# Row maxima per query half, tap steps spread over the head groups, and weight low parts and a bias moved on VectorE: a transformer layer on one core

## The chip, the core and the metric

The kernel runs as one program on one core of a Trainium2 chip. The metric is the device time of a launch in microseconds (us). The engines are PE (TensorE, matrix products), DVE (VectorE), ACT (ScalarE), POOL (GpSimd) and SP, whose queue issues most transfers. They run their own instruction lists side by side and meet through semaphores.

## What is computed

The input x is (2, 1024, 256). The program adds attention on the layer-normalized x, and then a layer of routed experts on the layer-normalized sum. The part of attention that the change touches:

```python
q = (x @ Wq).reshape(B, T, H, hd).transpose(0, 2, 1, 3)      # H = 16, hd = 16, T = 1024
attn = jnp.einsum('bhqd,bhkd->bhqk', q, k) * scale
kernels = jax.nn.softmax(kp.reshape(B, H, K1 * K2), axis=-1)  # 3x3, from the context, one per (b, h)
attn0 = jnp.where(mask, 0.0, attn)                            # causal
attn = lax.conv_general_dilated(attn0, kernels, padding 1, one group per head)
attn = jnp.where(mask, -jnp.inf, attn)
p = jax.nn.softmax(attn, axis=-1)
out = jnp.einsum('bhqk,bhkd->bhqd', p, v)
return out @ proj_W + proj_b
...
z = z + experts(rmsnorm(z))     # twice; 8 experts in 4 groups, the two best groups, the best expert of each
```

## The kernel before, in words

Block 1 makes projections, the context's 3x3 kernels and so on. Block 2 is attention, block 3 the output projection, the residual, the norms, the router and the experts.

**Block 2.** The 32 (batch, head) pairs are eight **head groups** of four heads (`NG`, `GH`); two groups share one **unit** u of 128 channels. Since the convolution over queries and keys is linear in q and k, DVE multiplies the query by its taps instead (`taps`, nine steps of 128x512 for a half of 512 queries: three `TENSOR_SCALAR` and six `SCALAR_TENSOR_TENSOR`, L1062 and L1068 of the profile); ACT rounds the result to the format of fast matmuls (`round_q`, qhi), DVE forms the rest (`low_parts`, qlo), SP writes both to DRAM and loads them back in the layout of a head (`load_kq1` into Q1, L766; `load_q2` into Q2, L778). The convolution at the causal edge needs a correction for a query's own key and its neighbour, the **diagonal scores**: POOL multiplies them out (`prepare`, ten operations a half), PE sums them with `sumsel` (item "diag", L952), and `own_terms` on POOL adds their share to the result.

A softmax takes two passes. First each query's maximum: PE makes scores from the high parts in chunks of up to 128x512, and DVE reduces each from a ring of three PSUM banks (item "max", L960 in PE, L1095 and L1099 in DVE). A group has 48 chunks: for each of its heads 4 for query tiles 0 to 3 (widths 128 to 512) and 8 for tiles 4 to 7. When all are done, `finish_max` combines and negates them (nm), PE transposes (item "turn_m", L965), DVE copies (mrow), and ACT's queue places them by one transfer as one more row of Q1 (`place_max`, L915), so that the second pass subtracts them within its matmul. Second pass: a group has 12 **slots** (`ITEMS`), 0 to 3 for query half 0 against key tiles 0 to 3 (widths 512, 384, 256, 128), 4 to 7 for half 1 against key tiles 4 to 7 (the same widths) and 8 to 11 for half 1 against key tiles 0 to 3. In a slot PE makes four heads' scores (L994, L995, mask L999), ACT takes exponentials (L898), PE multiplies by v (L1014).

`stage_ring` says in which slot of group g the maxima of group g+1 lie: six in each of slots 2 to 9, the whole of the diagonal products of a unit in slot 1 of an odd group, the turn in slot 10. In even groups 0, 2 and 4 DVE also makes both tap halves of the next unit, three steps in each of slots 0 to 2 and 6 to 8. PE puts scores and ring items in one written order; every engine follows its own. Before group 0 all of group 0's maxima, diagonal products and taps are made with nothing beside them.

**Block 3.** The weights of the experts come in as 16 pieces of 128x1024. ACT rounds each (L1782), and a **low part** (rest) is subtracted: the first ten on POOL (L1482), the last six on DVE at the end of its preparation. In the same time DVE goes through the first pass's steps: four residuals (L1915) each followed by the addition of the projection's bias (L1918; the bias row is a slice of vkeep), statistics, scaling by operations on 128x8 (L2108, L2109), eight scalings (L2114), and eight more (L2145); PE transposes and makes router logits, DVE routes, POOL gathers rows, and the first hidden product of an expert (L1720) waits for the low parts and for `xTlo`.

## Time and profile before

| | |
|---|---|
| median of 3 runs | 1100.94 us (1093.5 to 1101.89) |
| the profiled execution | 1094.08 us, its span 1092.3 us |
| mean granted clock of PE | 0.856 |
| busy share of PE, DVE, ACT, POOL | 82%, 59%, 39%, 38% |
| block 2's first maxima to its first scores | 150.7 to 183.7 us |
| groups 0, 1 to 6, 7 | 183.7 to 248.0, to 571.3, to 606.5 us |
| start of block 3 to the first hidden product | 606.5 to 696.2 us |

Each number of a stage is a stretch of the profiled execution. The granted clock is a share of full speed: 1.00 is 2.4 GHz and 0.50 is 1.2 GHz; a mean between them says for how much of a stretch either held. A stretch in which PE is busy nearly throughout ends later when the clock is lower; one in which it is not ends with the chain that PE waits for.

### The profile page before, as it was taken

What the parts mean: (1) busy time and instruction counts of PE and PEld (TensorE: products, weight loads), DVE (VectorE), ACT (ScalarE), POOL (GpSimd) and SP (SyncE); (2) the same over time, 40 slices, a digit from 0 to 9 for tenths busy, and PEclk for the clock granted to TensorE, in tenths of its full rate; (3) what the DMA queues carried; (4) which work ended last, traced back from release to release, by engine and by line L of the source; (5) the groups of instructions that cost most, each with busy time, mean ns of one, the idle gap of its engine ahead of it and who ended that gap; (6) DMA issues with size and microseconds to landing.
All of it is one profiled execution on the core that took longest, in us unless ns stands there. A gap on an engine that the chain in (4) does not pass through costs nothing. (4 is left out here: it accounts for less than half of the span.)

```text
span 1092.3 us, 17124 instructions
## 1 busy us (share of the span) xinstructions
PE 899.4 (82%) x5320; PEld 661.0 (61%) x5320; DVE 639.5 (59%) x1690; ACT 421.2 (39%) x739; POOL 410.4 (38%) x421
## 2 busy tenths in 40 slices
PE   4768347999999999999999503598999999999992
PEld 2456135556555565556555303488888888888892
DVE  6951576593848485948460294664746466475434
ACT  0423101333432443343446323245446446544441
POOL 6111373442061405240110260335465454647541
PEclk8777755678967898889999855699999999999997
DMA  7061162037253715471610662122134114414524
GB/s 270 17 175 36 63 181 70 29 115 195 54 150 130 201 51 146 145 201 52 175 49 11 225 252 77 35 88 98 54 122 141 59 69 141 140 55 142 172 69 135
DMA packets 84798, 125.36 MB, mean 115 GB/s; under 512 B 26468, under 2 KB 56935, under 8 KB 84583
## 3 DMA queue, kind: packets, MB, share of 16 engines
q1 hardware_dynamic: 75494, 99.96, 30.4%
q0 software_dynamic: 8832, 24.13, 6.5%
q8 instruction: 52, 0.85, 0.3%
q14 instruction: 36, 0.29, 0.1%
q10 hardware_dynamic: 384, 0.13, 0.0%
HBM read 82.62 MB, written 41.44 MB: 114 GB/s over the span
## 5 line engine op out<-in xcount | busy, mean ns | idle before, releaser
L898 ACT ACTIVATE Pt<-spair 128x1024 f32<-128x1024 f32 (+1 forms) x192 | 155.0, 812 | 250.7 <-PE spair L999 194.6
L960 PE MATMUL ring<-K,Q 96*128 96x512 f32 (+2 forms) x356 | 152.4, 459 | 42.1 <-DMA Q<-q_parts_scratch 35.9
L1095 DVE CUSTOM_DVE_ANT_0 ring<-ring,max_mask 128x512 f32<-128x512 f32 (+3 forms) x268 | 135.1, 526 | 76.0 <-PE ring L960 75.0
L994 PE MATMUL spair<-Q,K 97*128 97x512 f32 (+3 forms) x384 | 158.0, 411 | 4.9 <-DMA Q<-mrow 2.6
L995 PE MATMUL spair<-Q,K 96*128 96x512 f32 (+3 forms) x384 | 144.5, 376 | 0.0
L1612 POOL DMA_INDIRECT y_tokens<-yo,y_row x92 | 97.5, 1060 | 118.4 <-ACT yo L1816 106.5
L960 PEld LDWEIGHTS ring<-K,Q 96*128 96x128 f32 x356 | 76.3, 228 | 90.4 <-DVE mx L1095 35.9
L1604 POOL DMA_INDIRECT xd<-x_tokens,x_row x92 | 101.7, 1106 | 69.0 <-DVE x_row L2065 42.1
L2181 DVE TENSOR_TENSOR xTlo<-xb,xThi 128x256 fp32r<-128x256 f32 x92 | 39.0, 424 | 150.1 <-ACT xThi L1847 149.6
L994 PEld LDWEIGHTS spair<-Q,K 97*128 97x128 f32 x384 | 83.1, 216 | 31.6 <-ACT Pt L898 14.8
L1835 ACT ACTIVATE h<-hb 128x512 f32<-128x512 f32 x92 | 55.0, 598 | 106.7 <-PE hb L1720 106.7
L1014 PE MATMUL pv<-Pt,vaug 128*32 128x512 f32 (+3 forms) x768 | 92.2, 556 | 0.9
L995 PEld LDWEIGHTS spair<-Q,K 96*128 96x128 f32 x384 | 82.3, 214 | 5.3
L864 POOL TENSOR_TENSOR esum<-e 128x32 f32<-128x32 f32 x8 | 2.0, 252 | 206.2 <-ACT e L909 206.0
L1720 PE MATMUL hb<-w1hi,xThi 128*128 x184 | 61.4, 415 | 21.2 <-DVE xTlo L2181 18.5
L1099 DVE TENSOR_REDUCE mx<-ring 128x1 f32<-128x512 f32 x88 | 60.5, 688 | 24.2 <-PE ring L960 23.6
L999 PE MATMUL spair<-mask_k,identb 128*128 128x130 bf16 (+2 forms) x288 | 70.8, 246 | 0.0
L1742 PE MATMUL yb<-w2hi,hThi 128*128 x368 | 67.1, 304 | 1.8 <-ACT yo L1816 0.9
L2176 DVE TENSOR_TENSOR hTlo<-tb,hThi 128x512 fp32r<-128x512 f32 x92 | 63.6, 691 | 8.3 <-ACT hThi L1841 3.6
L1816 ACT COPY yo<-yb 128x256 f32<-128x256 f32 x92 | 34.4, 374 | 80.3 <-PE yb L1742 79.7
L1742 PE MATMUL yb<-w2lo,hThi 128*128 x368 | 59.0, 283 | 0.0
L1720 PE MATMUL hb<-w1hi,xTlo 128*128 x184 | 58.9, 402 | 0.0
(325 smaller groups left out, 1724.5 us busy)
## 6 DMA issues: line engine op xcount, KB each, us to landing
K<-k_parts_scratch SPq DMA_DIRECT2D x64, 192.0 KB, 4.5
Q<-q_parts_scratch SPq DMA_DIRECT2D x64, 192.0 KB, 5.3
Q<-q_parts_scratch SPq DMA_DIRECT2D x128, 96.0 KB, 2.7
yg<-y_tokens SPq DMA_DIRECT2D x32, 256.0 KB
q_parts_scratch<-qhi SPq DMA_DIRECT2D x8, 768.0 KB, 3.7
q_parts_scratch<-qlo SPq DMA_DIRECT2D x8, 768.0 KB, 4.1
w1lo<-in_w1T SPq DMA_DIRECT2D x8, 512.0 KB, 9.0
w2lo<-in_w2T SPq DMA_DIRECT2D x8, 512.0 KB, 9.7
```

The lines of the kernel that those rows point to most:

```text
L898: nc.scalar.activation(Pt[:, n % 2, 2 * pair:2 * pair + 2, off:QB], spair[pair][:, :, off:QB], ACT.Exp).then_inc(p_ready, 1)
L960: last = nc.tensor.matmul(bank[:, 0:hi - lo], Q1[0:MROW, slot, qt * P:(qt + 1) * P], K[0:MROW, slot, lo:hi], start=True, stop=True)
L994: nc.tensor.matmul(bank[:, o:QB], K[:, slot, keys], Q1[:, slot, q0:q1], start=True, stop=False)
L995: last = nc.tensor.matmul(bank[:, o:QB], K[0:MROW, slot, keys], Q2[:, qb, h, o:QB], start=False, stop=not masked)
L999: last = nc.tensor.matmul(bank[:, a:b_], identb[:], mask_k[:, ma - kt * P:mb - kt * P], start=False, stop=True)
L1014: last = nc.tensor.matmul(pv[32 * h:32 * h + 32, off:QB], vaug[:, c0:c0 + 32], Pt[:, n % 2, h, off:QB], start=(kt == FIRST_KT[qb]), stop=( ...
L1095: nc.vector.tensor_tensor_reduce(bank[:, 0:width], bank[:, 0:width], max_mask[:, QB - diag:QB - diag + width], 1.0, -BIG, ALU.add, ALU.max ...
L1604: pool.indirect_dma_start(xd[:, n % XB, :], None, xs_d[ph % B], at, bounds_check=T - 1).then_inc(xd_in[n % XB], 16)
L1612: pool.indirect_dma_start(ys_d[ph % B], at, yo[:, n % SL, :], None, bounds_check=2 * T + NTILE * P - 1).then_inc(y_out[n % SL], 16)
L1720: last = nc.tensor.matmul(hb[n % 2][:], xT[a][:, n % 2, c * P:(c + 1) * P], w1[b_][:, c, bass.ds(at, F)], start=(m == 0), stop=(m == 3 * D ...
L1742: last = nc.tensor.matmul(yb[:], hT[a][:, n % 2, f * P:(f + 1) * P], w2[b_][:, f, bass.ds(at, D)], start=(m == 0), stop=(m == 3 * FC - 1))
L2176: eng.tensor_tensor(hT[1][:, n % 2, :], tb[n % 2][:], hT[0][:, n % 2, :].bitcast(F32), ALU.subtract).then_inc(hlo_done, 1)
```

## The change

Block 2:
- The maxima of a group are made per query half. LOW is the 16 chunks of tiles 0 to 3, HIGH the 32 of tiles 4 to 7. Each half has its own negation, transpose, mrow and placing. Of the next group, LOW lies in slots 3 to 6, its turn in slot 9; 26 of HIGH in slots 7 to 11; the last six in slots 0 and 1 of the group itself, with the turn in slot 2. PE waits for the row of half 0 at slot 0 and for that of half 1 at slot 4.
- Before group 0 stand only its 16 LOW chunks, half of the diagonal products, and 12 of HIGH; the other 20 and the second half lie in slots 0 to 2, the turn in slot 3.
- A placing is four transfers of 1x4x128 (one head each) where a group's was one.
- Diagonal products come in halves, in slots 3 and 4 of odd groups.
- Tap halves 2 and 3 lie in group 0, three steps a slot as before, and halves 4, 5, 6 and 7 in groups 1, 2, 3 and 4, with one or two steps a slot in slots 0 to 6.
- The first query loads (`load_q1`) are split in low and high columns; SP's order changes. The taps of half 1 go to own3, oT and ao, no longer to Pt, and `own_terms(g)` runs in group g, behind its second turn.

Block 3: all 16 low parts are on DVE, ten behind L2145 at side tile 12 (ahead of the readout of the logits), two at tile 13, four at the end. The projection's bias is added to z ahead of the residuals (`add_bias`).

DVE at the start of block 2, before:

```order
L1068 SCALAR_TENSOR_TENSOR qf<-qT,kerP,q2b 128x512
L1062 TENSOR_SCALAR Pt<-qT,kerP 128x512 x3
L1078 TENSOR_TENSOR qlo<-qf,qhi 128x1536
L1068 SCALAR_TENSOR_TENSOR Pt<-qT,kerP,Pt 128x512 x6
L1078 TENSOR_TENSOR qlo<-Pt,qhi 128x1536
L1095 ISA ring,mx<-ring,max_mask 128x128
L1095 ISA mx 128x1
L1095 ISA ring,mx<-ring,max_mask 128x256
```

and after (L1119 and L1125 are the taps, L1135 low parts, L1155 a masked maximum; the second piece is the end of the LOW chunks):

```order
L1125 SCALAR_TENSOR_TENSOR own<-qT,kerP,ao 128x512
L1135 TENSOR_TENSOR qlo<-qf,qhi 128x1536
L1155 ISA ring,mx<-ring,max_mask 128x128
...
L1155 ISA ring,mx<-ring,max_mask 128x512
L1155 ISA mx 128x1
L1195 TENSOR_TENSOR mx<-mx,d 128x4x4 x2
L1198 TENSOR_SCALAR nm<-mx 128x16
L1164 COPY mrow<-ring 16x128
L1135 TENSOR_TENSOR qlo<-own,qhi 128x1536
L1155 ISA ring,mx<-ring,max_mask 128x512
L1155 ISA mx 128x1
```

The low parts of half 1 moved behind the turn of half 0; twelve HIGH chunks follow them.

PE in slots 2 and 3 of group 2, before (L994 to L999 scores and mask, L960 maxima of group 3, L1014 products with v):

```order
L1014 MATMUL pv<-Pt,vaug 32x384 x4
L960 MATMUL ring<-K,Q 128x512
L960 MATMUL ring<-K,Q 128x128
L994 MATMUL spair<-Q,K 128x128
L995 MATMUL spair<-Q,K 128x128
L999 MATMUL spair<-mask_k,identb 128x128
L960 MATMUL ring<-K,Q 128x512
L994 MATMUL spair<-Q,K 128x128
L995 MATMUL spair<-Q,K 128x128
L999 MATMUL spair<-mask_k,identb 128x128
L960 MATMUL ring<-K,Q 128x256
```

and after (L1051 to L1056 are scores and mask, L1071 products with v, L1023 the turn, L1028 the output's transposes, L1018 maxima of group 3):

```order
L1052 MATMUL spair<-Q,K 128x256
L1056 MATMUL spair<-mask_k,identb 128x130
L1071 MATMUL pv<-Pt,vaug 32x384 x4
L1023 MATMUL ring<-ident,nm 16x128
L1051 MATMUL spair<-Q,K 128x128
L1052 MATMUL spair<-Q,K 128x128
L1056 MATMUL spair<-mask_k,identb 128x128
L1028 MATMUL ring<-ident,oT 128x128 x4
L1051 MATMUL spair<-Q,K 128x128
L1052 MATMUL spair<-Q,K 128x128
L1056 MATMUL spair<-mask_k,identb 128x128
L1018 MATMUL ring<-K,Q 128x128
```

The turn of the group's own half 1 stands between slots 2 and 3, and the next group's maxima begin in slot 3. On ACT's queue its placing stands between two slots' exponentials, after:

```order
L946 ACTIVATE Pt<-spair 128x2x384 x2
L946 ACTIVATE Pt<-spair 128x2x256 x2
L966 DMA Q<-mrow 1x4x128 x4
L959 ACTIVATE e<-e 128x64
L946 ACTIVATE Pt<-spair 128x2x128 x2
L946 ACTIVATE Pt<-spair 128x1024 x2
```

where before this place held the exponentials alone, and a placing stood only behind the last slot:

```order
L898 ACTIVATE Pt<-spair 128x1024 x6
L889 CAST qhi<-qf 128x1536
L898 ACTIVATE Pt<-spair 128x1024 x2
L915 DMA Q<-mrow 1x32x128
L909 ACTIVATE e<-e 128x64
L898 ACTIVATE Pt<-spair 128x1024 x2
```

DVE in block 3 between the last scaling and the logits, before:

```order
L2145 SCALAR_TENSOR_TENSOR xn<-z,sd,vkeep 128x256 x8
L1945 COPY lg<-misc 128x96
L1949 TENSOR_REDUCE mm<-lg 128x8
L1950 TENSOR_REDUCE mm<-lg 128x8x4
L1951 TENSOR_TENSOR lg<-lg,mm 128x8x4
L1952 TENSOR_TENSOR lg<-lg,mm 128x8x8
```

and after, with the end of its preparation as a second piece:

```order
L2238 SCALAR_TENSOR_TENSOR xn<-z,sd,vkeep 128x256 x8
L1557 TENSOR_TENSOR w1lo<-w1lo,w1hi 128x1024 x8
L1557 TENSOR_TENSOR w2lo<-w2lo,w2hi 128x1024 x2
L2034 COPY lg<-misc 128x96
L2038 TENSOR_REDUCE mm<-lg 128x8
L2039 TENSOR_REDUCE mm<-lg 128x8x4
...
L2161 TENSOR_REDUCE wt<-scratch 128x8
L1557 TENSOR_TENSOR w2lo<-w2lo,w2hi 128x1024 x4
L2274 TENSOR_TENSOR xTlo<-xb,xThi 128x256 x2
```

Low parts now stand ahead of the logits' readout (L2034), and four, not six, at the end.

The diff, cut to its core:

```diff
+LOW = [(h, qt, 0) for h in range(GH) for qt in range(HQ)]
+HIGH = [(h, qt, c) for h in range(GH) for qt in range(HQ, TB) for c in range(2)]
+SPLIT = {0: 12}
+LOW_AT, HIGH_AT = (4, 4, 4, 4), (6, 5, 5, 5, 5)
+FINISH_LOW = 8
+TAP_HALVES = {0: (2, 3), 1: (4,), 2: (5,), 3: (6,), 4: (7,)}
+TAP_STEPS = {0: (0, 1), 1: (2, 3), 2: (4,), 3: (5,), 4: (6,), 5: (7,), 6: (8,)}
...
+            if g < 0:
+                low = [("max", 0, c) for c in LOW]
+                out += [(0, it) for it in low[:-HQ] + [("diag", 0, 0)] + low[-HQ:]]
+                out += [(1, ("turn", 0, 0))]
+                out += [(1, ("max", 0, c)) for c in HIGH[:split_of(0)]]
+                return out
+            left = HIGH[split_of(g):]
+            first = finish_high_at(g)
+            per = -(-len(left) // first)
+            out += [(n // per, ("max", g, c)) for n, c in enumerate(left)]
+            if g == 0:
+                out.append((1, ("diag", 0, 1)))
             if g >= 1:
                 out.append((3, ("out", g - 1, 1)))
+            if nxt < NG:
+                if nxt % 2 == 0:
+                    out += [(3 + half, ("diag", nxt // 2, half)) for half in range(2)]
+                out += spread(3, LOW_AT, [("max", nxt, c) for c in LOW])
+                out.append((FINISH_LOW + 1, ("turn", nxt, 0)))
+            out.append((FINISH_LOW, ("out", g, 0)))
+            if nxt < NG:
+                out += spread(3 + len(LOW_AT), HIGH_AT, [("max", nxt, c) for c in HIGH[:sum(HIGH_AT)]])
+            out.append((first, ("turn", g, 1)))
             return sorted(out, key=lambda a: a[0])
 
...
+            def load_q1(g, h, cols, done):
+
+                u, r = g // 2, HD * (GH * (g % 2) + h)
+                for part in range(2):
+                    sp.dma_start(Q1[part * KROWS:(part + 1) * KROWS, GH * (g % 2) + h, cols].bitcast(F32),
+                                 qs_d[0, u, r:r + HD, :, cols]).then_inc(done, 16)
...
+            sp.wait_ge(qhi_out, 16)
+            for h in range(GH):
+                load_q1(0, h, slice(0, QB), q1_low_in)
+            write_high(1)
             write_low(0)
-            write_high(1)
-            load_kq1(0)
+            sp.wait_ge(qhi_out, 32)
+            for h in range(GH):
+                load_q1(0, h, slice(QB, T), kq1_in[h])
+            load_q2(0, 0)
             write_low(1)
+            load_vprev(0)
+            load_q2(0, 1)
             load_kq1(1)
-            load_q2(0, 0)
-            load_q2(0, 1)
-            load_vprev(0)
...
+                    pool.wait_ge(ring_full, ring_index[("diag", u - 1, half)] + 1)
+                t0 = half * QB
+                pool.wait_ge(taps_done, max(n + 1, 2))
...
+            def place_max(g, half):
+
+                act.wait_ge(ring_free, ring_index[("turn", g, half)] + 1)
                 s0 = GH * (g % 2)
-                act.dma_start(Q1[MROW:MROW + 1, s0:s0 + GH, :].bitcast(F32), mrow[:]).then_inc(mrow_in, 16)
+                for h in range(GH):
+                    act.dma_start(Q1[MROW:MROW + 1, s0 + h, half * QB:(half + 1) * QB].bitcast(F32),
+                                  mrow[half][h * HQ:(h + 1) * HQ, :]).then_inc(mrow_in[half], 16)
 
             round_q(0)
             round_q(1)
-            place_max(0)
-            own_exps(0)
+            place_max(0, 0)
...
+                    if i == finish_high_at(g):
+                        place_max(g, 1)
+                        own_exps(g)
+                    if i == FINISH_LOW + 1 and g + 1 < NG:
+                        place_max(g + 1, 0)
+                    if g == 0 and i in (4, 10):
+                        round_q(TAP_HALVES[0][i // 6])
+                    if g and g in TAP_HALVES and i == 7:
+                        round_q(TAP_HALVES[g][0])
...
-                    pe.wait_ge(mrow_in, 16 * (g + 1))
                 if kt == FIRST_KT[qb]:
+                    pe.wait_ge(mrow_in[qb], 16 * GH * (g + 1))
...
+                m = mx[:, :, cols]
+                if half:
+                    s.link(nc.vector.tensor_tensor(m, m, mx[:, :, TB:TB + HQ], ALU.max))
                 for k in range(2):
-                    s.link(nc.vector.tensor_tensor(mx[:, :, 0:TB], mx[:, :, 0:TB],
-                                                   dv[k].rearrange("p t h -> p h t"), ALU.max))
+                    s.link(nc.vector.tensor_tensor(m, m, dv[k][:, cols].rearrange("p t h -> p h t"), ALU.max))
                 if g:
-                    dve.wait_ge(ring_full, ring_index[("turn_m", g - 1)] + 1)
-                nc.vector.tensor_scalar(nm[:].bitcast(F32R), mx[:, :, 0:TB], -1.0, None, ALU.mult).then_inc(nm_ready, 1)
-                dve.wait_ge(nm_ready, g + 1)
+                    dve.wait_ge(ring_full, ring_index[("turn", g - 1, half)] + 1)
+                nc.vector.tensor_scalar(nm[:, half].bitcast(F32R), m, -1.0, None, ALU.mult).then_inc(nm_ready, 1)
...
-            taps(1, range(3))
+            taps(1, range(9))
             low_parts(0)
-            taps(1, range(3, 9))
-            low_parts(1)
             for it in stage_items(-1, 0):
                 ring_give(it)
-            finish_max(0)
-            for it in stage_items(-1, NI):
+            finish_max(0, 0)
+            ring_give(("turn", 0, 0))
+            low_parts(1)
+            for it in stage_items(-1, 1)[1:]:
                 ring_give(it)
             for g in range(NG):
-                more = g % 2 == 0 and g // 2 + 1 < NU
-                n0 = 2 * (g // 2 + 1)
...
+    LOW_AT_TILE = {12: (0, 10), 13: (10, 12)}
...
-            for i in range(POOL_PIECES):
-                pool.wait_ge(whi_done, i + 1)
-                low_part(nc.gpsimd, i).then_inc(wlo_done[0], 1)
...
-                if q == 0:
-                    dve.wait_ge(xz_in[b], 16)
-
+                dve.wait_ge(biased, 4 * b + q + 1)
                 dve.wait_ge(misc_full, index[("aoT", b, DC - 1, 1)] + 1)
-                zz = z[:, b * HT + 2 * q:b * HT + 2 * q + 2, :]
-                x1 = xn[:, 2 * q:2 * q + 2, :]
-                ins = eng.tensor_tensor(x1, zz, misc[i % 2][:].rearrange("p (t d) -> p t d", d=D), ALU.add)
+                ins = eng.tensor_tensor(x1_rows(b, q), z_rows(b, q), misc[i % 2][:].rearrange("p (t d) -> p t d", d=D),
+                                        ALU.add)
                 drained(ins, it)
                 wait_drained(dve, it)
-                ins = eng.tensor_tensor(x1, x1, proj_b.unsqueeze(1).to_broadcast([P, 2, D]), ALU.add)
-                s.mark(ins) if q < 3 else ins.then_inc(x1_ready, 1)
+                if q == 3:
+                    eng.sem_inc(x1_ready, 1)
+
+            def add_bias(b):
+
+                dve.wait_ge(xz_in[b], 16)
+                for q in range(4):
+                    eng.tensor_tensor(z_rows(b, q), z_rows(b, q), proj_b.unsqueeze(1).to_broadcast([P, 2, D]),
+                                      ALU.add).then_inc(biased, 1)
+
...
+                if n < B and i == 0:
+                    add_bias(b)
                 for it in items_at(ph, i):
                     if it[0] == "proj":
                         residual(it)
+                if ph < 0 and i in LOW_AT_TILE:
+                    low_parts(*LOW_AT_TILE[i])
...
+            low_parts(12, len(pieces))
```

## Rows read from the trace of the kernel before

**Rows 1.** Stretches: start:end length, busy time by engine (instructions), granted clock, DMA share, GB/s

```profile
183.70:248.00 64.30, 61.41 (x282) 36.26 (x282) 44.20 (x111) 22.85 (x28) 32.28 (x25) 0.69 0.23 75
...
248.00:571.30 323.30, 309.51 (x1807) 190.16 (x1808) 211.08 (x640) 128.08 (x166) 82.77 (x72) 0.89 0.46 128
...
300.40:364.60 64.20, 58.83 (x285) 35.07 (x285) 43.79 (x113) 23.23 (x29) 31.25 (x25) 0.76 0.46 135
...
525.40:571.30 45.90, 44.53 (x286) 26.95 (x287) 29.09 (x99) 20.38 (x27) 3.95 (x6) 1.00 0.45 118
...
571.30:606.50 35.20, 34.28 (x239) 19.13 (x239) 2.36 (x8) 20.59 (x27) 2.20 (x2) 1.00 0.08 21
...
254.60:264.80 10.20, 10.20 (x42) 5.46 (x42) 2.75 (x10) 2.82 (x4) 0.00 (x0) 0.50 1.03 246
```

**Rows 2.** Timeline of DVE: start, duration, engine, line, operation, out<-in, [idle before <-releaser]

```profile
120.69 0.48 DVE L1062 TENSOR_SCALAR qf<-qT,kerP 128x512 f32<-128x512 f32 x1 [17.53 <-issue]
...
126.11 3.12 DVE L1062 TENSOR_SCALAR Pt<-qT,kerP 128x512 f32<-128x512 f32 x3
...
131.89 9.75 DVE L1068 SCALAR_TENSOR_TENSOR Pt<-qT,kerP,Pt 128x512 f32<-128x512 f32 x6
...
151.25 0.30 DVE L1095 CUSTOM_DVE_ANT_0 ring<-ring,max_mask 128x128 f32<-128x128 f32 x1 [5.71 <-PE ring L960]
...
153.09 0.73 DVE L1095 CUSTOM_DVE_ANT_0 spair<-spair,max_mask 128x512 f32<-128x512 f32 x1
...
157.21 0.33 DVE L1095 CUSTOM_DVE_ANT_0 spair<-spair,max_mask 128x128 f32<-128x128 f32 x1
...
180.45 0.18 DVE L1137 TENSOR_SCALAR nm<-mx 128x32 fp32r<-128x32 f32 x1
```

**Rows 3.** Timeline of PE over the same time and the first slots of group 0

```profile
150.74 1.11 PE L960 MATMUL ring<-K,Q 96*128 96x128 f32 x3 [32.14 <-DMA Q<-q_parts_scratch]
...
166.36 6.83 PE L952 MATMUL ring<-sumsel,dprod 128*128 128x8 f32 x32
...
183.70 0.80 PE L994 MATMUL spair<-Q,K 97*128 97x512 f32 x1 [2.55 <-DMA Q<-mrow]
...
196.89 0.27 PE L994 MATMUL spair<-Q,K 97*128 97x128 f32 x1
```

**Rows 4.** Timelines of POOL and of the queue of SP (SPq), the same time

```profile
142.85 1.09 POOL L850 TENSOR_TENSOR dprod<-Pt,kT 128x512 f32<-128x512 f32 x1
...
146.82 3.61 SPq L766 DMA_DIRECT2D Q<-q_parts_scratch  x8
```

**Rows 5.** Timeline of PE, group 1, slot 1

```profile
251.01 3.69 PE L952 MATMUL ring<-sumsel,dprod 128*128 128x8 f32 x32
```

**Rows 6.** Landing times of the placing transfer L915, then of the loads L766

```profile
DMA to landing us min/median/max: 2.1/2.2/3.0
...
DMA to landing us min/median/max: 3.0/5.3/9.7
```

**Rows 7.** Timeline of DVE, start of block 3

```profile
632.32 2.12 DVE L1918 TENSOR_TENSOR xn<-xn,vkeep 128x512 f32<-128x512 f32 x1
...
639.62 0.17 DVE L1900 TENSOR_TENSOR sd<-sd,mm 128x8 f32<-128x8 f32 x1
...
639.83 2.28 DVE L2108 TENSOR_TENSOR mv<-mm,sd 128x8 f32<-128x8 f32 x1
...
644.33 6.91 DVE L2114 TENSOR_SCALAR z<-xn,mv,sd 128x256 f32<-128x256 f32 x8
...
669.02 0.26 DVE L1945 COPY lg<-misc 128x96 f32<-128x96 f32 x1 [12.70 <-PE misc L1678]
...
688.70 6.90 DVE L1482 TENSOR_TENSOR w2lo<-w2lo,w2hi 128x1024 fp32r<-128x1024 f32 x6
```

**Rows 8.** Timelines of POOL and PE, start of block 3

```profile
623.25 13.39 POOL L1482 TENSOR_TENSOR w1lo<-w1lo,w1hi 128x1024 fp32r<-128x1024 f32 x5 [9.45 <-ACT w1hi L1782]
...
626.82 1.99 PE L1671 MATMUL misc<-proj_w,xnT 128*128 128x256 f32 x8 [0.75 <-DVE xn L1915]
```

236 lines of the change are left out of this document (126 added, 110 removed).

## Prediction

> **What bounds the kernel now.** I read the table of stretches first [rows 1]. Block 2 (attention) and the start of block 3 hold the change. Head groups 1 to 6 take 323.3 us with TensorE (PE) busy for 309.5, so they are bound by PE, but at a mean granted clock of 0.89 of full speed: 323.3 x 0.89 = 287.7 us of work at full clock, 35.6 us given away. Group 0 takes 64.3 us at 0.69. Group 6, which has neither tap steps nor diagonal products, takes 45.9 us at clock 1.00; group 2, with both halves of the taps, 64.2 at 0.76, which is 48.8 at full clock. The start of block 3, behind attention, is the opposite: there a chain on VectorE (DVE) sets the end [rows 7].
>
> Second, the timelines before the first scores. PE stands still for 32.1 us until the first queries land, at 150.74 [rows 3]. Before that DVE makes the tap products: nine steps of the first half in 5.4 us (120.69 to 126.11), of the second half 3.12 us for three and 9.75 for six, beside GpSimd (POOL) [rows 2]. Then come 48 maxima and the diagonal products (6.83 us in PE), minus the maxima at 180.45, first scores at 183.70 [rows 2, 3].
>
> Third, the clock in a group. In group 1 PE does the diagonal products at 251.01, back to back [rows 5]; right behind them the stretch 254.6 to 264.8 runs with PE busy throughout and the clock at 0.50, the lower level, 1.2 GHz [rows 1]. Such a spell costs 5.1 us.
>
> **Start of attention.** From the end of a half's taps to the issue of its loads passed 146.82 - (131.89 + 9.75) = 5.2 us before [rows 2, 4] (ScalarE's rounding, write, landing). The first half alone is now waited for: 126.1 + 5.2 = 131.3. Eight small loads take 3.6 us to issue [rows 4], and as PE now waits for all eight, the last lands after another 3.0 (the shortest landing of the old ones, [rows 6]): 137.9 instead of 150.7. That is not what ends last, though. POOL's preparation now waits for both halves of the taps: these, with POOL idle, end at 126.1 + 5.4 = 131.5. POOL's ten operations of a half took from the end of DVE's half at 126.1 to 142.85, that is 16.7 us [rows 4], beside DVE's taps; mostly without those I take 14.5, to 146.0. Half the diagonal products is 3.4 us, 149.4. The last four low maxima, 1.84 us for the four of one head (151.25 to 153.09, [rows 2]), with PE's lead-in end at 152.0; combining and negating 0.9: 152.9. From there to the first scores passed 183.70 - 180.45 = 3.3 us [rows 2, 3]; four placing transfers instead of one add three issues, 1.5 us by their 0.52 median [rows 6]: 157.7. But PE has twelve high maxima in its order ahead of the scores, and DVE the low parts of the second half (2.4 us) ahead of them. The eight of a head take 4.12 us (153.09 to 157.21), so twelve take 6.2, and DVE ends near 162.5; PE is some three banks, 1.5 us, ahead. **First scores at 161**, 22.7 earlier; with POOL as slow as before 163, without the low parts in the way 158.
>
> **Group 0.** It takes over twenty high maxima and half of the diagonal products. Slots 0 to 2 (narrow scores follow at 196.89) lasted from 183.70 to 196.89, 13.2 us [rows 3]. Now DVE has in them 20 x 4.12/8 = 10.3 us of maxima and nine tap steps, 5.4 us alone and 12.9 beside POOL [rows 2]: 15.7 to 23.2, I take 20, since POOL is only partly at work: +6.8. Then PE waits in slot 4 for the second half's placing: the last maximum, negation, transpose, copy, four issues and a landing of 2.2 to 3.0 us run beside only two narrow slots; I put the stop at 4.3 us, between 2 (shortest landing, quick copy) and 9 (a landing like the slowest load's 9.7, [rows 6]). Six maxima of group 1 are left to group 1: -3.1. I take the clock as slightly better, -1.4. 64.3 + 6.8 + 4.3 - 3.1 - 1.4 = 70.9, and **group 0 ends near 232, 15.5 us (taken cautiously) before its 248.0**; between 10 and 22.
>
> **Groups 1 to 7.** Start from 287.7 us at full clock. The halves of the taps are spread over groups 1 to 4, so groups 2 and 4 lose what DVE made PE wait, 48.8 - 45.9 = 2.9 each: -5.8. New: four issues in place of one, twice a group, on ScalarE's queue, ahead of exponentials; PE feels some 0.5 us a group: +3.0. New: PE waits at the widest scores of slot 4 until the second half's row is placed. In groups without diagonal products the two narrow slots are about 5 us of PE's work, and the chain from the last maximum (negation to scores 3.3, plus 1.5 of issues, plus combining, plus ScalarE's queue behind exponentials) some 6.7: 1.7 us each, three times: +5.1. In groups 1, 3 and 5 the first diagonal half lies in slot 3 and fills it: 0. For the second half in slot 9, placed three slots ahead of use, no wait at all. The tap halves: DVE was busy 29.1 of 45.9 us in group 6 [rows 1], and a half adds 5.4 to 12.9 us and 1.8 of low parts, 44 at most; covered while a group takes 48, and if not it costs 2 to 3 us in each of four groups. The clock: before, it gave away 35.6. Here neither bound is narrow. If each group runs as group 6 did, nothing; if each new stop in an even group sets off a spell as at 254.6, 5.1 us, and each odd group keeps its own (some 3.6 us), 26. I take the middle, half: +13.2. In sum 287.7 - 5.8 + 3.0 + 5.1 + 13.2 = 303.2 against 323.3, **-20.1**. Group 7 had no maxima and took 35.2 us; it now does six high maxima of its own (about 2.5 us in PE) and has a stop: **+3.3**.
>
> **Weights and bias.** DVE's chain behind the projection had four bias additions of 2.12 and more beside POOL's low parts; the last ended at 634.4 [rows 7]. Without them the last residual ends with PE's last projection: 626.82 + 1.99 - 0.75 wait + 0.7 = 628.8 [rows 7, 8], so -5.65. The bias is added beforehand, in DVE's idle time while PE transposes; z was landed then. Next, two operations on 128x8 took 2.28 and 2.27 us, while their like on either side take 0.17 [rows 7]: POOL was in a low part (13.39 us for five, 2.6 each, [rows 8]). Without POOL: -4.2. Eight scalings took 6.91 us, an estimate that one and a half blocks of 2.7 went on POOL: -4.1. ScalarE's roundings come earlier and can hold its square root by one rounding: +1.2. x is ready 12.7 earlier. The ten low parts on DVE then lie where it stood 12.70 us waiting for logits [rows 7]; six took 6.90, so ten take 11.5: covered, with 1.2 us to spare. Two more between logits and exponentials: +2.0 (2.3 less a short wait). Four at the end, not six: -2.3. **Sum -13.0**, between 9 and 14; -5.9 if four of the ten stand out of their cover.
>
> That a tiny operation took as long as a POOL instruction is how the sharing shows itself here. The Trainium skill (SBUF — State Buffer, section "SBUF: two separate sides") says that VectorE and GpSimd take a common pair of ports as an exclusive lock for a whole instruction; the trace agrees (2.28 us against 2.34 to 2.8 of POOL's). Were it instead an even split, the two would have cost 0.2 us more than alone and the block would give back 4 us less.
>
> **Sum.** 15.5 + 20.1 - 3.3 + 13.0 = 45.3 off the profiled 1094.1: 1048.8. The profiled execution lies 6.9 us under the median of the three runs (1100.9), whose spread is 8 us; I add half of that. **1052 us.**
>
> **Rivals.** *The clock stays up* (0.15): the long back-to-back stretches of diagonal products are halved and group 6 never fell; 13.2 us less in the groups and some 4 in group 0: 1035. *The clock falls at every stop* (0.20): each group now has a stop at slot 4; then all six give 5.1, and the odd ones 3.6 beside, 41 instead of 13: 1080. For it speaks that the fall at 254.6 came with so little idle time; against it, that group 6 had PE waits and stayed at full clock. The Trainium skill (TensorE: Matmul & The Clock Gate, section "A second HAM failure mode: psum-queue depth-cycling") tells of a kernel whose clock swings between both levels because PE idles briefly and often between groups of matmuls as it cycles through PSUM banks; that rule stands with this rival, and in the trace group 6, which cycles its ring too, speaks against it (clock 1.00). *Block 3 gives half* (0.08): ScalarE's roundings come later than the cover, and low parts delay the logits' readout: 7 us, 1059. *The small placings land late* (0.04), the other side: the eight placing transfers of a group go out while K and Q loads hold the DMA engines (share 1.03 at 254.6, [rows 1]). If they land like the slowest load, 9.7 us and not 3.0 [rows 6], PE stops 6.7 us longer in slot 4 of each of eight groups: +54, and with the clock 1106 to 1134. It decides for slower from 6 us lost per group, (1101 - 1052)/8. Against it: the one placing landed in 3.0 at most. *The change doesn't do in the groups what it does in the order*: clock and DVE waits as before, and 8.1 us of issues and stops on top, 1052 + 20.1 + 5 = 1077; it is counted with the second rival.
>
> **How the numbers follow.** The forecast itself has 0.53. The range takes in the first two rivals nearly whole: 1030 to 1082. One per cent (11 us) is about what a measurement of this kernel can tell from no change. Everything but the late placings and a sum of bad ends lies below 1090: faster 0.92, within 1% 0.04, slower 0.04.
>
> **What would show it.** First scores at 158 to 163. In group 0 a PE wait for a placed row at slot 4 of about 4 us, in groups 2, 4, 6 of 1 to 3, in 1, 3, 5 none. Group lengths near 50 with clocks of 0.93 to 1.00; no group as low as 0.76. In block 3 no POOL low part, the 128x8 pair at 0.17 us, DVE's wait for logits down to about 1 us, first hidden matmul some 13 us sooner relative to the end of attention. I am wrong if the waits for the placed row are over 6 us, if the clock stays near 0.85, or if DVE paces groups 1 to 4.

## The result, and where the time went

The change made the kernel slower. Beside the runs of before it measured 1120.7 us (median of 4) against 1100.5 (4): ratio 1.019, interval 1.011 to 1.027; in a later measurement (below) 1125.3 against 1087.9: 1.033, 1.026 to 1.041. Ratios take the runs within 1.5% of their kernel's fastest and medians take all runs, so the two can differ by over 1% where few runs stand beside many, and the traces shown for block 3 alone, one placing, early turn, filled stop and taps first are of runs outside those 1.5%.

The profiled execution took 1113.1 us, its span 1111.4 against 1092.3: 19.1 longer. The stages add up to it:

| stage | before | after | forecast | found |
|---|---|---|---|---|
| first scores of group 0 | 183.7 | 162.0 | -22.7 | -21.7 |
| group 0 | 64.3 | 81.3 | +7.2 | +17.0 |
| groups 1 to 6 | 323.1 | 352.5 | -20.1 | +29.4 |
| group 7, to the last output copy | 34.4 | 37.6 | +3.3 | +3.2 |
| from there to the first hidden product | 90.7 | 77.5 | -13.0 | -13.2 |
| the rest of block 3 | 396.1 | 400.5 | 0 | +4.3 |

The stretches of the trace after, which answer to [rows 1] (length, busy time and instructions of PE, its weight loads, DVE, ACT, POOL, then the granted clock, DMA share, GB/s): group 0, groups 1 to 6, group 2, group 6, group 7, a piece of group 1, and the rest of block 3.

```profile
162.03:243.35 81.32, 74.14 (x314) 44.94 (x313) 51.84 (x148) 23.04 (x28) 33.23 (x27) 0.63 0.28 86
243.35:595.86 352.51, 321.42 (x1817) 197.87 (x1813) 223.79 (x680) 128.45 (x166) 73.56 (x66) 0.84 0.43 117
306.29:365.17 58.88, 52.77 (x290) 31.30 (x286) 38.42 (x115) 21.82 (x28) 19.18 (x16) 0.83 0.46 133
541.32:595.86 54.54, 49.54 (x291) 29.66 (x287) 31.76 (x105) 20.45 (x27) 3.54 (x4) 0.87 0.40 98
595.86:633.46 37.60, 35.19 (x247) 20.04 (x243) 7.79 (x26) 20.02 (x27) 3.56 (x4) 1.00 0.08 21
257.30:275.60 18.30, 18.30 (x75) 12.12 (x79) 7.99 (x26) 4.64 (x6) 2.21 (x2) 0.50 0.62 159
710.94:1111.40 400.46, 363.45 (x2494) 325.44 (x2494) 210.09 (x541) 189.95 (x428) 197.39 (x186) 0.96 0.31 103
```

Read the clock column first. Groups 1 to 6 had 0.89 and now have 0.84: 352.5 x 0.84 is 296 us at full clock against 288, so 8 of the 29 us are longer work and waits, and 21 are clock.

Then part the groups by kind. Time given away to the clock is length times one minus the clock, added over three groups:

| | before | given away | after | given away |
|---|---|---|---|---|
| groups 1, 3 and 5 | 154.2 | 12 | 184.1 | 33 |
| groups 2, 4 and 6 | 168.8 | 24 | 168.4 | 24 |

The whole loss of the six groups lies in the odd ones. Four more traces of the order of before (below) have 154 to 171 us in the odd groups and 165 to 176 in the even ones, three more of the changed order 181 to 193 and 175 to 177. Group 3 before and after:

```profile
364.89:415.89 51.00, 50.65 (x318) 31.97 (x318) 32.90 (x107) 20.48 (x27) 5.19 (x7) 0.93 0.46 119
365.17:426.41 61.24, 55.64 (x323) 35.13 (x319) 39.72 (x118) 21.91 (x28) 15.80 (x14) 0.83 0.42 114
```

Among the even groups, group 6 lost about what groups 2 and 4 gained. It shows one mechanism without taps or diagonal products in the way: 45.9 us at 1.00 became 54.5 at 0.87. Group 2, which the tap halves had made slow (64.2), gained only 5.3.

The timeline of group 6 shows where. PE at slots 3 and 4 and, second, the chain that it waits for: the negation on DVE, the placing on ACT's queue:

```profile
550.35 0.28 PE L1023 MATMUL ring<-ident,nm 128*16 128x128 f32 x1
...
553.13 0.49 PE L1018 MATMUL ring<-K,Q 96*128 96x512 f32 x1
558.19 0.77 PE L1051 MATMUL spair<-Q,K 97*128 97x512 f32 x1 [4.57 <-issue]
558.75 0.63 PE L1052 MATMUL spair<-Q,K 96*128 96x512 f32 x1
...
548.09 0.17 DVE L1198 TENSOR_SCALAR nm<-mx 128x16 fp32r<-128x16 f32 x1
...
550.98 2.44 ACTq L966 DMA_DIRECT2D Q<-mrow  x4
```

The maxima were negated at 548.09, but the transpose L1023 stands behind slot 2's products and begins at 550.35, 2.3 us later. The four transfers are issued from 550.98 to 553.42; PE has finished slot 3 at 553.6 and takes up slot 4 only at 558.19, **4.57 us of standing** (the profile calls the releaser "issue"; the wait ahead of those scores is for the placed row and for half 1 of Q2, and Q2's loads had landed by 544). So the last transfer landed some 4.8 us after its issue ended, 5.4 after it began. From 558.19 on a product L1052 of 512 columns takes 0.63 us, where before slot 4 had 0.40: the clock fell in the stop. The same four issues in group 7, where no loads of K and Q are under way, and PE behind them:

```profile
605.52 2.44 ACTq L966 DMA_DIRECT2D Q<-mrow  x4
...
609.50 0.47 PE L1051 MATMUL spair<-Q,K 97*128 97x512 f32 x1 [2.22 <-ACT Pt L946]
```

There slot 4 begins 1.5 us after the last issue ended (the stop is 2.22 us, and what ends it is an exponential that stood behind the placings), and the clock stayed at 1.00. So the last transfer needed at most 1.5 us there and 4.8 in group 6, beside the loads. Over groups 0 to 7 this wait is the largest one of PE (waits of 195 to 640: us in total, times, the longest):

```profile
PE spair L1051 <- issue: 23.8, 6, 4.9
```

The six stops are 3.9 us in group 0, 4.3 in group 2, 2.3 in group 4, 4.6 in group 6, and, where none was forecast, 3.8 in group 3 and 4.9 in group 5:

```profile
383.07 0.76 PE L1051 MATMUL spair<-Q,K 97*128 97x512 f32 x1 [3.80 <-issue]
...
500.37 0.77 PE L1051 MATMUL spair<-Q,K 97*128 97x512 f32 x1 [4.89 <-issue]
```

Group 1 alone has none. In groups 3 and 5 the stop can hardly be what lowered the clock: it was at 0.50 from 379.7 and 495.8 on, 0.4 and 0.3 us after PE had stopped. The low clock lasted 20.5 us in each, where group 3 had 6.7 before (370.7 to 377.4).

In odd groups both halves of the diagonal products now stand right behind the narrow scores. In group 1, where one piece took 3.69 us at full clock [rows 5]:

```profile
253.47 1.90 PE L1008 MATMUL ring<-sumsel,dprod 128*128 128x8 f32 x16
...
257.06 0.44 PE L1018 MATMUL ring<-K,Q 96*128 96x128 f32 x1 [1.34 <-DMA Q<-q_parts_scratch]
...
261.22 3.10 PE L1008 MATMUL ring<-sumsel,dprod 128*128 128x8 f32 x14
```

the first half took 1.90 us, the clock fell between it and 257 beside a wait of 1.34 us for K and Q, and the second half took 3.53 at the low clock. The sixth stretch above (257.3 to 275.6, clock 0.50) lies in that spell, which runs from 256.8 to 277.3, 20.5 us; the one before lasted 10.2 us.

The start of attention went as forecast. POOL's preparation of the first half, the diagonal products that wait for it, the first scores and those of slot 3:

```profile
131.02 2.54 POOL L896 TENSOR_TENSOR dprod<-qf,kT 128x512 f32<-128x512 f32 x1 [25.95 <-DVE own L1125]
...
145.14 1.09 POOL L896 TENSOR_TENSOR dprod<-own,kT 128x512 f32<-128x512 f32 x1
...
126.75 0.75 DVE L1125 SCALAR_TENSOR_TENSOR own<-qT,kerP,own 128x512 f32<-128x512 f32 x1
...
130.19 0.75 DVE L1125 SCALAR_TENSOR_TENSOR own<-qT,kerP,ao 128x512 f32<-128x512 f32 x1
...
162.03 0.63 PE L1051 MATMUL spair<-Q,K 97*128 97x512 f32 x1
...
188.43 0.31 PE L1051 MATMUL spair<-Q,K 97*128 97x128 f32 x1
```

Group 0's slots 0 to 2 took 26.4 us (188.43 - 162.03) where [rows 3] gave 13.2 and I had taken 20.

Block 3, which answers to [rows 7] (DVE: the bias added in advance, the small operation, the scalings, the low parts):

```profile
648.12 2.50 DVE L2001 TENSOR_TENSOR z<-z,vkeep 128x512 f32<-128x512 f32 x4 [12.01 <-DMA z<-in_x]
...
661.33 0.17 DVE L2201 TENSOR_TENSOR mv<-mm,sd 128x8 f32<-128x8 f32 x1
661.53 0.17 DVE L2202 TENSOR_TENSOR mv<-mv,sd 128x8 f32<-128x8 f32 x1
661.62 2.79 DVE L2207 TENSOR_SCALAR z<-xn,mv,sd 128x256 f32<-128x256 f32 x8
...
670.41 9.17 DVE L1557 TENSOR_TENSOR w1lo<-w1lo,w1hi 128x1024 fp32r<-128x1024 f32 x8
...
705.73 4.63 DVE L1557 TENSOR_TENSOR w2lo<-w2lo,w2hi 128x1024 fp32r<-128x1024 f32 x4
```

The operations on 128x8 are back at 0.17 us, the scalings at 2.79 (6.91), and eight of the low parts follow L2238 at once.

### The profile page after: what moved, and what is told of

It reads as the page before. It is cut to its first block and busy times, and to the rows that moved or that the text cites. A ratio compares the mean times of both kernels' runs of the same rounds, so it can differ in the third digit from the quotient of the medians.

```text
span 1111.4 us, 17306 instructions
## 1 busy us (share of the span) xinstructions
PE 917.7 (83%) x5328; PEld 672.3 (60%) x5328; DVE 639.9 (58%) x1752; ACT 421.5 (38%) x739; POOL 376.5 (34%) x411
## 5 line engine op out<-in xcount | busy, mean ns | idle before, releaser
L1018 PE MATMUL ring<-K,Q 96*128 96x256 f32 (+3 forms) x377 | 172.1, 474 | 34.0 <-DMA Q<-q_parts_scratch 19.3
L1155 DVE CUSTOM_DVE_ANT_0 ring<-ring,max_mask 128x512 f32<-128x512 f32 (+3 forms) x281 | 142.3, 527 | 93.5 <-PE ring L1018 91.3
L1051 PE MATMUL spair<-Q,K 97*128 97x512 f32 (+3 forms) x384 | 163.1, 425 | 26.0 <-issue 23.8
L1052 PE MATMUL spair<-Q,K 96*128 96x512 f32 (+3 forms) x384 | 150.7, 392 | 0.0
L1018 PEld LDWEIGHTS ring<-K,Q 96*128 96x128 f32 x377 | 88.2, 240 | 74.9 <-DVE mx L1155 29.9
L1051 PEld LDWEIGHTS spair<-Q,K 97*128 97x128 f32 x384 | 85.7, 223 | 65.9 <-issue 46.6
L1071 PE MATMUL pv<-Pt,vaug 128*32 128x512 f32 (+3 forms) x768 | 92.9, 561 | 0.1
L1052 PEld LDWEIGHTS spair<-Q,K 96*128 96x128 f32 x384 | 85.9, 224 | 6.1
L910 POOL TENSOR_TENSOR esum<-e 128x32 f32<-128x32 f32 x8 | 2.0, 251 | 252.2 <-ACT e L959 175.9
L1159 DVE TENSOR_REDUCE mx<-ring 128x1 f32<-128x512 f32 x96 | 66.0, 688 | 32.8 <-PE ring L1018 32.5
L1056 PE MATMUL spair<-mask_k,identb 128*128 128x130 bf16 (+2 forms) x288 | 73.1, 254 | 0.0
L1887 ACT COPY yo<-yb 128x256 f32<-128x256 f32 x92 | 34.4, 373 | 84.0 <-PE yb L1813 84.0
L1056 PEld LDWEIGHTS spair<-mask_k,identb 128*128 128x128 bf16 x288 | 32.0, 111 | 52.7 <-issue 49.1
```

What stands on the lines that cost most here:

```text
L1018: last = nc.tensor.matmul(bank[:, 0:hi - lo], Q1[0:MROW, slot, qt * P:(qt + 1) * P], K[0:MROW, slot, lo:hi], start=True, stop=True)
L1051: nc.tensor.matmul(bank[:, o:QB], K[:, slot, keys], Q1[:, slot, q0:q1], start=True, stop=False)
L1052: last = nc.tensor.matmul(bank[:, o:QB], K[0:MROW, slot, keys], Q2[:, qb, h, o:QB], start=False, stop=not masked)
L1056: last = nc.tensor.matmul(bank[:, a:b_], identb[:], mask_k[:, ma - kt * P:mb - kt * P], start=False, stop=True)
L1071: last = nc.tensor.matmul(pv[32 * h:32 * h + 32, off:QB], vaug[:, c0:c0 + 32], Pt[:, n % 2, h, off:QB], start=(kt == FIRST_KT[qb]), stop=( ...
L1155: nc.vector.tensor_tensor_reduce(bank[:, 0:width], bank[:, 0:width], max_mask[:, QB - diag:QB - diag + width], 1.0, -BIG, ALU.add, ALU.max ...
```

## The experiments

**The two parts alone.** The edit of the first is block 3 of the changed kernel on block 2 of before, of the second the reverse; in short:

```diff
-def block3(...)      # low parts on POOL, bias after each residual
+def block3(...)      # all on DVE, bias added to z in advance
```

> The kernel before with block 3 of the changed kernel (low parts on DVE, bias added to z in advance), block 2 untouched. In the trace of the changed kernel the first hidden product comes 77.5 us after the last output copy of attention, 90.7 before, so 13.2 less; but the rest of block 3 took 4.3 us more (400.5 against 396.1). Theory A, that the 4.3 us are the clock's chance and no cost of the change: about 1094 - 13 = 1081 profiled, ratio 0.988. Theory B, that the change costs them: 1085, ratio 0.992. If the loss of the changed kernel were in block 3 (it is not, by the trace), this would be slower than before.

Measured: ratio 0.993 (0.987 to 1.000); medians of all runs 1079.4 (10) and 1093.4 (25). The stretch to the first hidden product was 79.6 us against 90.7. A second measurement, whose expectation was

> Block 3's part alone once more, beside the kernel with the taps first, on one chip: ratio 0.993 was measured with an interval of 0.987 to 1.000, while the two stretches in the trace give 0.988. Expected 0.988 to 0.993.

gave ratio 1.000 (0.992 to 1.008), medians 1089.9 (12) and 1105.7 (17), the stretch 79.0. So 11 to 13 us leave the stretch each time, and the whole gains 0 to 1.4%: what it gains is as large as what the clock gives and takes elsewhere.

> The changed kernel with block 3 of before. By the traces block 2 lost 21.7 us less at its start against 17.0 more in group 0, 29.4 in groups 1 to 6 and 3.2 in group 7, 28 in sum: 1094 + 28 = 1122, ratio about 1.026, and a mean granted clock in groups 1 to 6 near 0.84, the two parts adding up. The rival, that block 3's shorter start is what lowers or moves the clock elsewhere, would give less than 1115 here.

Measured: ratio 1.044 (1.029 to 1.060), 1128.5 us. Groups 1 to 6 took 355.6 us at clock 0.83. The rival, under 1115, is out: the loss is all in block 2, and it is there again in each trace.

**The changed kernel again,** beside the others of one measurement:

> The changed kernel itself, unedited, beside the other three on one chip, since the runs of before spread by 5 per cent between calls and its ratio of 1.019 was taken elsewhere. Expected 1.02 again; if it lies at 1.03 to 1.04 (as the part with block 2 alone suggests, 1.044), the kernels with a shorter or filled stop gained 2 to 3 per cent and not 1.

Measured: 1.033 (1.026 to 1.041), 1125.3 us; groups 1 to 6 359.2 us at 0.81, group 6 54.8 at 0.88, group 0 81.3.

**A shorter stop.** Q1 is laid out by query half, so that a placing is one transfer:

```diff
-Q1 = sb("Q1", [MROW + 1, 2 * GH, T], F32R)
+Q1 = sb("Q1", [MROW + 1, 2, 2 * GH, QB], F32R)
...
-for h in range(GH):
-    act.dma_start(Q1[MROW:MROW + 1, s0 + h, half * QB:(half + 1) * QB].bitcast(F32), mrow[half][h * HQ:(h + 1) * HQ, :])
+act.dma_start(Q1[MROW:MROW + 1, half, s0:s0 + GH, :].bitcast(F32), mrow[half][:])
```

> The changed kernel with Q1 laid out by query half, so that a half's placing is one transfer instead of four. Theory stop: in group 6 PE stands 4.6 us ahead of slot 4's scores and the clock falls there; three issues less (1.8 us) make the stop about 2.8 us in groups 2, 4 and 6. If the low clock hangs on the stop being long, those groups return to clock 1.00 there and lose 4.6 to 8 us each, and the total falls by 15 to 25, to about 1090 to 1098; if any stop brings it, only 1.8 us go in three groups and the total falls by about 6, to 1107. Theory transfers: landing (about 5 us behind the loads of K and Q) is what counts and not the issues: 1110.

Measured: ratio 1.006 (1.000 to 1.012), 1093.1 us. PE's waits at the scores of groups 1 to 6 fell from 19.9 us in five stops to:

```profile
PE spair L1051 <- issue: 4.1, 4, 2.3
...
535.19:588.32 53.13, 49.87 (x290) 29.66 (x287) 32.57 (x105) 20.56 (x27) 3.72 (x4) 0.87 0.40 100
```

but group 6 (second row) still has clock 0.87 and takes 53.1 us. The issues were a cost; the stop in group 6 is now 2.28 us, and the low clock comes all the same. It comes in groups 2 and 4 too (55.0 us at 0.88, 57.5 at 0.85), although the three stops that are left beside group 6's come to 1.8 us together. The odd groups, whose stops of 3.8 and 4.9 us are down to 0.6 us and less, take 184.1 us in sum, as without this edit.

**No stop.** All HIGH chunks of the next group come in its predecessor, and the turn of half 1 in slot 0:

```diff
-LOW_AT, HIGH_AT = (4, 4, 4, 4), (6, 5, 5, 5, 5)
+LOW_AT, HIGH_AT = (4, 4, 4, 4), (7, 7, 6, 6, 6)
...
-    return 3 if g == 0 else 2
+    return 3 if g == 0 else 0
```

> The changed kernel with all 32 HIGH chunks of the next group in slots 7 to 11 (7, 7, 6, 6, 6) and the turn of half 1 in slot 0 of its group, so that the placed row is there three slots before use; group 0 is as in the changed kernel. Theory stop: without the stop at slot 4 groups 2, 4 and 6 keep the full clock (group 6: 54.5 us back to about 47), groups 1, 3 and 5 gain little, because there no stop was seen and the clock fell at the diagonal halves: about 20 to 25 us less, 1090. Theory narrow slots: the clock falls because slots 2 and 3 hold narrow scores and no or few maxima, whatever the stop; then with still emptier slots 0 to 2 the clock falls as before in every group, and only the 4.6 us stops go: about 1103.

Measured: ratio 0.999 (0.985 to 1.013), 1098.1 us. Groups 6 and 2, then 1 to 6:

```profile
549.23:595.32 46.09, 44.61 (x291) 26.53 (x287) 31.01 (x106) 20.46 (x27) 3.56 (x4) 1.00 0.47 115
305.43:358.71 53.28, 48.51 (x291) 28.41 (x287) 38.52 (x116) 21.83 (x28) 19.23 (x16) 0.94 0.53 146
239.46:595.32 355.86, 338.38 (x1817) 207.63 (x1813) 223.69 (x681) 128.67 (x166) 73.47 (x66) 0.81 0.44 117
```

Group 6 is back at 46.1 us and clock 1.00, and it has 45.3 to 46.2 us at 1.00 in the four other traces with this edit (below), against 53.8 to 54.8 at 0.87 or 0.88 in the four of the changed order: there the stop decided. Group 4 nevertheless took 61.3 us, with the spell from the end of slot 3 on, and the odd ones 64 to 66, so the stop isn't the only trigger. (The expectation took groups 1, 3 and 5 to have had no stop; groups 3 and 5 had one, and without it they are no shorter.) Nor is it a needed one: in one of the five traces of the order of before (block 3 alone) group 6 fell in slot 2 and took 50.5 us at 0.90. Both edits together:

> Both edits together: HIGH all in the group before and its turn in slot 0, and a placing of one transfer. Each alone came to the time of before (ratios 1.006 and 0.999, where the changed kernel had 1.019). If issues and stop are two separate costs, both go: eight groups save 1.8 us of ScalarE's queue twice over what the early turn alone gave, ratio about 0.985 to 0.99. If the one transfer only helped through the stop, which the early turn has taken away already, nothing more comes: 0.999.

Measured: 1.012 (0.997 to 1.028), 1095.8 us: nothing was gained over one edit that this measurement can tell. Group 6 45.4 us at 1.00, group 2 57.5 at 0.82.

**Work in place of idling.** Twelve products of 96x512 ahead of the wait for the placed row, then, in another kernel, eight behind slot 2 and eight behind slot 3:

```diff
+if qb and g and pair == 0:
+    for _ in range(12):
+        nc.tensor.matmul(spair[pair][:, 0, :], K[0:MROW, GH * (g % 2), 0:P], Q1[0:MROW, GH * (g % 2), QB:T], start=True, stop=True)
 pe.wait_ge(mrow_in[qb], 16 * GH * (g + 1))
```

> The changed kernel with twelve products of 128x512 put in PE's order ahead of the wait for the row of half 1, in groups 1 to 7; their result is overwritten by the scores behind them, so nothing of the computation changes. They are pure extra work, about 0.3 us each, 3.5 us a group at full clock. Theory clock: the clock falls because PE does little in narrow slots 2 and 3 and then stands; filled, groups 2, 4 and 6 keep the full clock and become 4 to 8 us shorter although PE has more to do, the odd groups, whose stop is covered, become 3.5 us longer or gain too if they keep the clock; total 5 to 20 us under the changed kernel, ratio about 1.005 to 1.015. Rival, that the loss is the waiting itself and the clock's falls come from elsewhere: even groups the same (the filling hides in the stop), odd ones and group 7 longer by 3.5 to 7 us, ratio 1.03.

Measured: 1.013 (1.008 to 1.018), 1098.7 us. In its profile group 4 has 3.6 us in slot 4 (full clock), groups 1 to 3, 5 and 6 have 6.4 to 7.8, and 1.5 to 1.9 us of stop are left behind the products in groups 2 to 6. That the filling helps so little because it comes after PE has gone through the narrow slots is a reading; the next edit tests it.

```diff
+if g and i in (2, 3):
+    pe.wait_ge(p_ready, 2 * (g * NI + i) + 1)
+    for _ in range(8):
+        nc.tensor.matmul(spair[0][:, 0, :], K[0:MROW, ...], Q1[0:MROW, ...], start=True, stop=True)
```

> The changed kernel with eight products of 96x512 after slot 2's and eight after slot 3's work in groups 1 to 7, their result overwritten: 16 products of about 0.25 us at full clock, 4 us a group, 28 in all, partly inside the stop at slot 4. Theory clock (PE does too little from slot 2 to the stop, and the clock falls there): with these the clock stays up in slots 4 to 6 of most groups (slot 4: 3.5 to 4.5 us and not 6.4), so that each group is 4 to 8 us shorter in spite of the work, ratio to before 1.00 to 1.01 where the changed kernel had 1.019 and 1.033. Rival, that PE's own work sets the time: 1.035 to 1.05.

Measured: 1.017 (1.004 to 1.030), 1108.6 us beside a before of 1105.7. The total alone settles nothing: 28 us of extra products cost nothing that can be seen against the changed kernel's 1.019 and 1.033, and the intervals overlap. The groups tell more. Groups 6, 2, 3, 4 and then 1 to 6:

```profile
532.92:581.52 48.60, 47.56 (x306) 29.59 (x302) 32.65 (x105) 20.47 (x27) 3.76 (x4) 1.00 0.42 109
306.72:357.59 50.87, 47.88 (x307) 29.66 (x303) 39.36 (x115) 21.84 (x28) 19.96 (x16) 1.00 0.56 154
357.59:422.46 64.87, 63.69 (x338) 40.99 (x334) 40.69 (x118) 21.95 (x28) 16.50 (x14) 0.79 0.39 108
422.46:473.99 51.53, 47.98 (x306) 29.65 (x303) 39.32 (x115) 21.84 (x28) 16.52 (x14) 1.00 0.56 152
242.80:581.52 338.72, 326.55 (x1912) 206.70 (x1908) 228.72 (x680) 128.62 (x166) 76.84 (x66) 0.90 0.45 122
```

Groups 2, 4 and 6 took 50.9, 51.5 and 48.6 us at clock 1.00, with 4 us of useless products in each; the changed kernel took 58.9, 55.0 and 54.5 without them (62.8, 59.3 and 54.8 the second time). So in the even groups **the clock falls at slot 4 because PE does too little between slot 2 and the placed row**: more work there, and nothing else changed, kept it up in all three, in the one trace that there is. The stop is part of that idleness and not all of it, as groups 2 and 4 fell with hardly any (one placing) and group 4 with none (early turn). The odd groups, where the loss lies, were not saved: 63.9, 64.9 and 58.9 us, 187.7 in sum. In group 3 (64.9 us at 0.79) the clock fell with PE busy throughout, just behind the first diagonal half:

```profile
365.30:372.30 7.00, 7.00 (x57) 5.77 (x55) 4.14 (x12) 1.72 (x5) 2.11 (x3) 1.00 1.02 237
372.30:399.60 27.30, 27.30 (x107) 17.51 (x106) 11.63 (x38) 5.79 (x8) 5.15 (x5) 0.50 0.23 59
```

Eight of these products in group 6, and slot 4 right behind them, without a stop:

```profile
547.59 2.02 PE L1099 MATMUL spair<-Q,K 96*128 96x512 f32 x8
549.55 0.47 PE L1051 MATMUL spair<-Q,K 97*128 97x512 f32 x1
```

**The diagonal products** in slots 5 and 9, with early turn and one transfer:

```diff
-out += [(3 + half, ("diag", nxt // 2, half)) for half in range(2)]
+out += [((5, 9)[half], ("diag", nxt // 2, half)) for half in range(2)]
```

> Early turn and one transfer, with the diagonal halves of odd groups in slots 5 and 9 instead of 3 and 4. In every trace so far the clock was low in slots 4 and 5 of groups 1, 3 and 5 (9.8 and 6.7 us where 3.9 and 4.4 stand at full clock). Theory diagonal: they fall because narrow scores and sixteen narrow products come together; moved apart, odd groups are 55 to 58 us, not 59 to 64, together 12 to 20 us less, ratio 0.98 or below. Rival: the products lower the clock wherever they stand, the spell moves to slots 6 or 10 and the total stays within 5 us of the same kernel with them in slots 3 and 4.

Measured: 1.021 (1.006 to 1.035), 1105.1 us; without that edit 1.012. Group 3 has slots 4 and 5 at 3.5 and 5.7 us, at full clock, as the theory had it, but slots 8 and 9 at 7.2 and 11.4: the spell had moved, as the rival said, and the odd groups take 179.7 us in sum where they took 180.1. It began in slot 8, ahead of the second half's products, though, and in group 1 it began in slot 3, where no diagonal products stand any more. And in two other traces (early turn and one transfer, without and with the split below) group 5, and groups 3 and 5, ran both halves in slots 3 and 4 at full clock: 1.90 us each, groups of 50.3, 53.3 and 50.4 us. So the diagonal products go along with the low clock in most odd groups, but don't bring it by themselves. What makes the odd groups' spells so long, and with them the larger part of the loss, is **not settled**.

**LOW from slot 2,** with early turn and one transfer:

```diff
-LOW_AT, HIGH_AT = (4, 4, 4, 4), (7, 7, 6, 6, 6)
+LOW_AT, HIGH_AT = (4, 4, 4, 4), (6, 6, 5, 5, 5, 5)
...
-                out += spread(3, LOW_AT, [("max", nxt, c) for c in LOW])
+                out += spread(2, LOW_AT, [("max", nxt, c) for c in LOW])
```

> Early turn and one transfer, with LOW of the next group from slot 2 on (2 to 5) and HIGH in slots 6 to 11 (6, 6, 5, 5, 5, 5), so that both narrow slots 2 and 3 hold maxima beside the narrow scores, as before the change. Theory narrow slots: more groups keep the clock, 5 to 15 us less than with LOW from slot 3. Rival: the loads of K and Q for the next group are issued at the group's start and land in slots 2 to 3 (a wait of 1.3 us was seen in slot 3 of group 1), so PE waits 1 to 3 us in each group in slot 2 and falls there all the same: 5 to 15 us more.

Measured: 1119.5 us (4 runs, 1109.7 to 1131.3) beside 1090.4. Slot 2 of groups 2 and 4 took 10.2 and 10.4 us where it took 2.4; PE's largest sum of waits in the groups is now that for the loads:

```profile
PE ring L1018 <- DMA Q<-q_parts_scratch: 17.2, 7, 4.9
```

The rival, that the loads aren't there yet in slot 2, is right.

**Group 0.** All 32 HIGH chunks ahead of its scores (`SPLIT = {0: 32}`), first on the changed kernel, then with early turn and one transfer:

> The changed kernel with all 32 HIGH chunks of group 0 ahead of its scores instead of 12; only the diagonal's second half stays in slot 1. In the changed kernel slots 0 to 2 of group 0 took 26.4 us, 13.2 before, at the low clock. Theory placement: twenty maxima cost PE about 0.6 to 0.8 us each at the low clock in slots 0 to 2, where scores fill PE already, but ahead of the scores they cost 0.5 (DVE's pace) and PE has nothing else: first scores 10 us later (172), slots 0 to 2 about 15 us, the end of group 0 the same or 2 to 4 us earlier. Rival, that overlap is worth it: the end of group 0 comes 5 to 10 us later.

Measured: 1.035 (1.031 to 1.040), 1124.8 us, like the changed kernel's 1.033. First scores at 173.0, and this is group 0:

```profile
173.04:240.23 67.19, 62.52 (x293) 38.12 (x291) 40.83 (x116) 23.06 (x28) 30.24 (x25) 0.68 0.21 70
```

It ends at 240.2 where the changed kernel beside it had 242.6: starting the scores 12 us earlier, with twenty maxima still to come, had bought nothing.

> All three: HIGH early, one transfer, and group 0's 32 HIGH chunks ahead of its scores. As with the split alone I expect the end of group 0 at 235 to 240 us, as without it; the total as for early turn and one transfer (1.012) or up to 5 us less. If it is 10 us or more better, the overlap in group 0 was a cost of its own.

Measured: 0.999 (0.986 to 1.011), 1097.0 us. Not settled against 1.012.

**PE kept busy while it waits for the first queries,** on block 3's part alone:

```diff
+for _ in range(90):
+    nc.tensor.matmul(spair[0][:, 0, :], K[0:MROW, 0, 0:P], K[0:MROW, 0, 0:QB], start=True, stop=True)
```

> Block 3 of the changed kernel on the kernel before (ratio 0.993), with 90 products of 96x512 in PE while it waits for the first queries, their result overwritten later. Theory clock: group 0's 20 us given away and the prologue's low clock come from PE standing for 32 us; with PE busy there the prologue's maxima and slots 0 to 2 run at full clock: 3 to 8 us less, ratio 0.987. Rival: DVE paces the prologue and the clock falls again in the 10 us between the last of these products and the first query: no difference, 0.993. If the products run at the low clock throughout (0.43 us each, 39 us) they delay the first maxima by up to 7 us.

Measured: 1.003 (0.997 to 1.008), 1088.4 us. The products ran at 0.91 on average, and the clock was gone when the maxima came:

```profile
123.25 22.70 PE L1020 MATMUL spair<-K 96*128 96x512 f32 x90 [5.05 <-issue]
150.07 1.12 PE L960 MATMUL ring<-K,Q 96*128 96x128 f32 x3 [4.12 <-DMA Q<-q_parts_scratch]
...
123.25:145.95 22.70, 22.70 (x90) 18.29 (x90) 20.47 (x15) 2.95 (x2) 19.45 (x12) 0.91 0.27 103
150.07:183.05 32.98, 26.70 (x81) 20.45 (x81) 28.00 (x98) 0.26 (x1) 7.53 (x8) 0.50 0.58 156
```

After 22.7 us of back-to-back work a wait of 4.12 us was enough: the clock fell in it.

**What can be kept of the start.** Block 3's part, block 2 of before, and the order of the change's first steps:

```diff
-taps(1, range(3))
+taps(1, range(9))
 low_parts(0)
-taps(1, range(3, 9))
 low_parts(1)
...
-pool.wait_ge(taps_done, 2 * u + half + 1)
+pool.wait_ge(taps_done, max(2 * u + half + 1, 2))
```

> Block 3 of the changed kernel and block 2 of before, with one thing of the change's start: DVE makes both halves of the taps back to back, POOL's preparation waits for both, and the low parts follow. In the changed kernel the second half's taps ended at 131 us and not at 141.6, since POOL stood still meanwhile. Expected: the loads of the first queries are issued at about 138.6 instead of 146.8, POOL's preparation ends near 158.5 (157 before), just when PE comes to the diagonal products, so first scores 7.6 us earlier (near 176): 7 us under block 3 alone, ratio to before about 0.986. Rival: in block 2 an earlier start only shifts where the clock falls, and nothing is left of the 7 us.

Measured: **0.973 (0.956 to 0.991), 1069.1 us** (median of 6, beside 1105.7 of 17): faster than both. DVE's second half of taps, the first query loads, PE's first maxima and first scores:

```profile
125.85 4.19 DVE L1068 SCALAR_TENSOR_TENSOR Pt<-qT,kerP,Pt 128x512 f32<-128x512 f32 x6
...
137.32 3.61 SPq L766 DMA_DIRECT2D Q<-q_parts_scratch  x8
...
140.93 1.12 PE L960 MATMUL ring<-K,Q 96*128 96x128 f32 x3 [23.89 <-DMA Q<-q_parts_scratch]
...
175.92 0.79 PE L994 MATMUL spair<-Q,K 97*128 97x512 f32 x1 [2.55 <-DMA Q<-mrow]
```

The six operations take 4.19 us, not 9.75 [rows 2], the loads go out at 137.32 and not 146.82 [rows 4], and the first scores come at 175.9: 7.8 earlier, 7.6 were expected. The total gained more than that: block 3's part alone stood at 1089.9 us in the same measurement, 21 us more, where 7 were expected. The interval is wide enough for those 7 and block 3's 13 us, and for more; group 0 took 56.8 us at clock 0.84 in this profile, which may be the clock's chance.

## Why the prediction was wrong, by its steps

**Start of attention: right.** 162.0 for 161. The taps of both halves ended at 130.9 (131.5 forecast), POOL's ten operations took 14.1 us, 131.0 to 145.1 (14.5), and the last steps came in the order given.

**Group 0: wrong in size, 17.0 for 7.2.** I costed twenty more maxima by DVE's pace, with POOL beside it, and took 20 us for the three slots; they took 26.4. The stop at slot 4 was sized right (3.9 us for 4.3). In the trace DVE waits for PE there (0.3 to 0.6 us ahead of many a reduction), and PE has products of 512 columns at 0.63 to 0.8 us: it is at the low clock and is the bound. The step that failed is the silent one, that PE had room for them, and with it the clock, taken as slightly better than 0.69 (-1.4 us): it was 0.63. With all maxima ahead, group 0 took 67.2 us and the end moved by 2 us.

**Groups 1 to 6: the step that failed is the clock,** 43 of the 49 us between 303.2 forecast and 352.5 found. The forecast had it give away 13.2 us, half of what a spell of 5.1 us in each even group and 3.6 in each odd one would cost. Found: every group, 56.4 us in sum (352.5 x 0.16). Of this 35.6 had been there before, so 20.8 came on top, all in the odd groups, whose spells I took as unchanged: group 1's lasts 20.5 us for 10.2 and now holds the second diagonal half. The even groups only kept their 24 us, the stop's spell in place of that of the taps. Why the odd groups' spells became longer stays open.

The second step that failed is the stop, 5.1 us forecast and 19.9 found (part of it at the low clock, so it is not all on top of the 43). In the even groups it was 2.3 to 4.6 us for 1.7. I let the chain run from the last maximum; in group 6 it is held by the transpose's place in PE's order (2.3 us) and by the landing behind K and Q loads (5.4 us from the start of the last issue, as [rows 6] counts it, not 3.0), both of which I had rows for: the slowest load of [rows 6] stood beside the shortest. In odd groups I wrote 0, since the first diagonal half fills slot 3; groups 3 and 5 stood 3.8 and 4.9 us behind it.

The nearest rival was "the clock falls at every stop", given 0.20 and 1080 us. It was too low, with 41 us for the groups' clock where 56 were given away and a stop kept at 1.7 us, and its mechanism is only partly right: group 7's stop left the clock up, group 1 fell without a stop, and groups 3 and 5 fell as theirs began. What would have told: group 6's full clock was my witness against it, but that group had six maxima in each of slots 2 and 3, and I had myself written that these slots lose them. Products put there brought group 6 back to 1.00; the early turn did so too, with slot 2 just as empty of maxima, so in this order it took the narrow slots and the stop together.

The Trainium skill's rule beside that rival (TensorE: Matmul & The Clock Gate, "A second HAM failure mode: psum-queue depth-cycling") has brief and frequent idling between groups of matmuls make the clock swing between its levels. Group 6 fits it only in part: it falls to the low level with a single stop of 4.57 us and doesn't once the slots ahead are filled or the stop is gone; in group 3 of the filled kernel the clock fell with no idling at all.

**Late placings: a rival with 0.04, half right.** They did land late behind the loads, 3.3 us later than in group 7 and not 6.7, and PE stood for them in five of groups 1 to 6, 15 us longer in sum than forecast. The rest of its price of slower than before was reached by way of the clock.

**Group 7: right** (3.2 for 3.3): its stop of some 2 us in a stretch without loads left the clock at 1.00.

**Weights and bias: right in sum.** 13.2 for 13.0, and 11.1 to 13.1 in the other traces with this part. The bias was not quite in idle time: it waited for z until 648.12, but the four together took 2.50 us. The Trainium skill (SBUF — State Buffer, "SBUF: two separate sides") has VectorE and GpSimd lock a shared pair of ports for a whole instruction; with POOL still, the pair of small operations fell from 4.55 us to 0.34, so the trace agrees, and the taps at the start say it again: six operations of 9.75 us beside POOL, 4.19 without.

**The rest of block 3:** 4.3 us more at a clock of 0.96 for 0.97, where nothing had changed; block 2 alone, with block 3 of before, had 2.3 us of it (398.4). The repeat of the same program gave a span 11.7 us longer still. How much of a single profile's total is chance could be seen only from repeated runs, and my 8 us from three runs was too narrow: before alone had 25 runs from 1075 to 1131.

## What to carry to other kernels

Where PE is the bound and its clock is at stake, don't count only how long a new wait is: look at how much PE has to do in the slots ahead of it, and at what an edit takes out of them. With a wait of 4.6 us group 6 was 8.6 us longer; with 4 us of useless products in the slots ahead and in the wait it was 5.9 us shorter again. Then add up the groups by kind before you explain one: group 6 is the clean one to read, but the 29 us lay in groups 1, 3 and 5. An early start is worth only what the engine that is the bound behind it has room for; here the cheap part of it (taps first, with POOL held back until they are through) kept its 8 us, and with the elaborate part groups 0 to 6 lost 46.

## What the runs showed of the hardware

A small transfer of 2 KB landed some 4.8 us after its issue had ended behind loads of K and Q, and at most 1.5 us without them; four issues of them held ACT's queue for 2.4 us. PE's granted clock went from full to half in a wait of 4.1 us that followed 22.7 us of back-to-back products and in one of 4.57 us in group 6. It stayed full over one of 2.2 us in group 7, but fell at one of 2.28 us in group 6 with one transfer in place of four. It also fell with PE busy throughout the 7 us before, behind sixteen products of 8 columns (group 3 of the filled kernel), and stood at full through both diagonal halves in some groups and not in others of the same order. Such a half took 1.90 us at full clock and 3.53 at half. The same program's time varied by 5% from run to run on one chip, and the mean granted clock with it (0.875 at 1074.8 us, 0.841 at 1108.2).
